# Expert tiles of 512 tokens in place of 384 in a fused conv and mixture-of-experts block

### Which function is being tuned?

```python
# x: (16, 64, 56, 56) float32
x = x + conv_ref(ln_c(x), ...)           # involution-like 7x7 convolution, kernels made per pixel
t = to_tokens(x)                         # 16 * 3136 = 50176 tokens of 64 channels
t = t + ffn_ref(ln_t(t), ...)
x = from_tokens(t, x)

def ffn_ref(x, Wg, bg, W1, b1, W2, b2):  # E = 8 experts, D = 64, H = 256
    top_w, top_i = top_k(x @ Wg + bg, 2)
    top_w = softmax(top_w)
    w_dense = sum(one_hot(top_i, E) * top_w[..., None], axis=1)
    for e in range(E):
        h = gelu(x @ W1[e] + b1[e], approximate=False)
        out = out + w_dense[:, e:e + 1] * (h @ W2[e] + b2[e])
```

### Which lines change?

A tile has four blocks of 128 rows in place of three, so every buffer and every operation of the expert stage over a tile is 512 columns wide, and four transposes and four scatters belong to a tile. The fixed number of tiles, derived from the tile's size, goes from 158 to 125. The 28 loads of the residual and the convolution's output come at every fourth tile in place of every fifth. The blank tails written at the end of the gating stage are 512 rows each.

```diff
--- before.py
+++ after.py
@@ -44,7 +44,7 @@
 BATCHES = CHUNKS // BATCH
 BB = BATCH * GROUP
 DUOS = E * (E - 1) // 2
-TILE_BLOCKS = 3
+TILE_BLOCKS = 4
 TILE = TILE_BLOCKS * P
 TILES = (TOKENS + DUOS * (TILE - 1)) // TILE
 TABLE = 2 * P
@@ -1401,7 +1401,7 @@
     BLK = HID // P
     DUAL = CHUNKS // 2
     CT = 3
-    sum_at = {5 * d + 4: d for d in range(DUAL)}
+    sum_at = {4 * d + 4: d for d in range(DUAL)}
 
     with ExitStack() as ctx:
         def sb(name, shape, dt=F32):
```

### What does the profiler show before the change?

The page is one execution under the profiler, slowest core; times in us unless marked ns, Lnnn a source line. Parts: engine busy times, 40 slices in busy tenths (PEclk is TensorE's granted clock), DMA queues, the critical chain, the costliest instruction groups (busy, mean ns, idle before and its releaser), DMA issues. The chain is left out here.

```text
span 2344.8 us, 33300 instructions
## 1 busy us (share of the span) xinstructions
PE 1944.7 (83%) x10208; PEld 1196.1 (51%) x10208; DVE 1509.8 (64%) x2687; ACT 826.4 (35%) x1540; POOL 944.0 (40%) x1011
## 2 busy tenths in 40 slices
PE   8976898979899999899999974308898988889955
PEld 5653444445555455554555444306566665556634
DVE  4444565657787968788788886615565666656634
ACT  4431121112222222222232223206566666666620
POOL 7101000000333422434223447745666667676750
PEclk9987999989999999999999985559999999999986
DMA  9967777777777777777777833138888888888749
GB/s 288 191 139 193 189 181 182 196 186 193 201 205 196 209 201 206 202 202 195 197 206 209 216 93 97 46 114 245 244 240 245 253 240 243 245 249 250 228 135 367
DMA packets 286759, 475.91 MB, mean 203 GB/s; under 512 B 118193, under 2 KB 190436, under 8 KB 263614
## 3 DMA queue, kind: packets, MB, share of 16 engines
q1 hardware_dynamic: 250013, 425.05, 67.5%
q0 software_dynamic: 30528, 34.27, 5.4%
q10 hardware_dynamic: 6048, 14.57, 1.7%
HBM read 392.67 MB, written 83.77 MB: 203 GB/s over the span
## 5 line engine op out<-in xcount | busy, mean ns | idle before, releaser
L969 POOL DMA_INDIRECT token_rows<-gate_rows,gate_index x392 | 410.6, 1048 | 964.5 <-DVE gate_index L1293 850.7
L1171 DVE TENSOR_TENSOR prod<-z_ps,r_all 119x896 f32<-119x896 f32 x512 | 544.5, 1084 | 168.0 <-PE z_ps L1084 144.7
L1503 POOL DMA_INDIRECT mixed<-exp_mix,exp_xt x474 | 470.2, 992 | 237.4 <-issue 126.9
L1088 PE MATMUL z_ps<-xq,band 112*119 112x448 f32 x1024 | 442.1, 569 | 40.4 <-DVE prod L1171 40.2
L1526 ACT ACTIVATE exp_hid<-exp_h_ps,exp_pack 128x384 f32<-128x384 f32 x632 | 345.3, 573 | 172.6 <-PE exp_h_ps L1569 169.3
L1088 PEld LDWEIGHTS z_ps<-xq,band 112*119 112x119 f32 x1024 | 185.8, 190 | 248.9 <-issue 182.3
L1569 PE MATMUL exp_h_ps<-exp_tok,exp_pack 128*128 128x384 f32 x1264 | 272.7, 360 | 20.8 <-issue 20.5
L1001 ACT ACTIVATE ob<-o_ps 128x448 f32<-128x448 f32 x64 | 34.8, 544 | 614.4 <-PE o_ps L1101 614.4
L1578 PE MATMUL exp_y_ps<-exp_hid,exp_pack 128*64 128x384 f32 x1264 | 242.9, 506 | 0.0
L1569 PEld LDWEIGHTS exp_h_ps<-exp_tok,exp_pack 128*128 128x128 f32 x1264 | 224.3, 197 | 28.7 <-issue 28.0
L1101 PE MATMUL o_ps<-prod,pick 119*32 119x448 f32 x2048 | 237.2, 556 | 0.8 <-DVE prod L1171 0.3
(11 more groups left out here) (205 smaller groups left out, 2117.8 us busy)
## 6 DMA issues: line engine op xcount, KB each, us to landing
xq<-xs SPq DMA_DIRECT2D x192, 896.0 KB
exp_pack<-packs SPq DMA_DIRECT2D x316, 321.5 KB
exp_xt<-token_rows SPq DMA_DIRECT2D x158, 120.0 KB
xs<-xpad SPq DMA_DIRECT2D x32, 448.0 KB, 5.8
co<-ob SPq DMA_DIRECT2D x64, 224.0 KB, 16.2
xin<-in_x_dram SPq DMA_DIRECT2D x8, 1568.0 KB, 11.9
merge_yt<-mixed ACTq DMA_DIRECT2D x28, 448.0 KB, 5.9
mixed<-exp_mix,exp_xt POOLq DMA_INDIRECT x474
```

The costliest lines, as they stand in the source:

```text
L969: pool.indirect_dma_start(out=token_rows[:, :], out_offset=bass.IndirectOffsetOnAxis(ap=index[b % RR][:, j:j + 1], axis=0), in_=rows[b % R ...
L1088: mm = nc.tensor.matmul(zt, band[t % BR][rows_in, at:at + MF], maps, start=True, stop=True)
L1171: nc.vector.tensor_tensor(prod[(NU * t + u) % PR][:, :, :].rearrange("p m (d x) -> p m d x", d=D), z_ps[(NU * t + u) % 3][0:MF, :, 0:CN].r ...
L1503: pool.indirect_dma_start(out=mixed[:, :], out_offset=bass.IndirectOffsetOnAxis(ap=xt[t % XT][:, j, ROW_ID:ROW_ID + 1].bitcast(U32), axis= ...
```

### How long did it take before?

| | before |
|---|---|
| time, median of 3 runs | 2344.5 us (2343.12 to 2347.75) |
| profiled execution: its time, its span | 2346.57 us, 2344.8 us |
| PE busy | 1944.7 us (83%) |
| DVE busy | 1509.8 us (64%) |
| ACT busy | 826.4 us (35%) |
| POOL busy | 944.0 us (40%) |
| scatters of the expert stage, first and last start | 1594.7 and 2265.0 us |
| granted TensorE clock, 1600 to 2200 us | 0.95 to 0.98 |

### Did it help?

Change in run time: -0.54%.

| | before | after |
|---|---|---|
| time, median of 21 runs each | 2347.75 us | 2334.26 us |
| ratio, with its 95% interval | | 0.9946 (0.9933 to 0.996) |
| profiled execution: its time, its span | 2346.57, 2344.8 us | 2337.99, 2336.2 us |
| first to last start of the expert stage's scatters | 670.3 us | 657.9 us |
| last scatter's start to the end of the span | 79.8 us | 84.3 us |

The change makes the kernel 0.54% faster, 13 us. One of the 21 runs after took 6458.7 us, in a slow state, and is left out of the ratio. In the two profiled executions the spans differ by 8.6 us: the scatters take 12.4 us less from the first to the last, the first one starts 0.7 us earlier, and what follows the last one takes 4.5 us more.

What follows compares the result with a forecast made beforehand. The prediction took loads as the bound before and GpSimd's scatters after: +33 us for added scatters, -50 for waiting removed, +6 for filling and tails, sum -11, so 2333 us, range 2316 to 2356 us.

Steps and rivals of the forecast that it cites:

- The scatter floor: Expert stage: GpSimd, issuing 500 scatters for 474, becomes the bound at 5.13 us a tile, 642 us in all, 33 us more.
- Some 12 us of the 62 will be left at the bursts: Expert stage: of about 62 us GpSimd idles beyond its own pace, most goes and some 12 stay at load bursts (-50).
- What holds it up is the loads: the bytes at 245 GB/s: Expert stage before: loads, 4.29 us a tile, hold GpSimd up; with 22 MB less they would need about 590 us.
- The strongest other side: Expert stage: waits behind 28 residual and convolution loads stay; only 26 added scatters and the fill count, giving 2383 us.
- Filling and tails, +6 us: Filling the expert pipeline with larger tiles costs perhaps 5 us more, the larger blank tails 1 us.

Runs made afterwards that it cites:

- run 158: Not a run label: part of "could run 158 tiles in 608 us", the pace of GpSimd's scatters for the 158 tiles of the kernel before.

### Why the prediction came true, and which part of its reason was wrong

**The main cause of the gain.** In the kernel before, the loads for the expert stage were asked for too late, by two limits of SyncE's queue that hid behind each other: its own work of 3.3 us a tile and 3.8 us for each large burst, and a ring of nine row buffers that come free only when scatters have landed. GpSimd's scatters, which could run 158 tiles in 608 us at 1.28 us each, took 671 us. With twelve row buffers the kernel before took 2329.9 us against 2350.4 us, without SyncE's two register reads a tile 2337.0 against 2348.8 us, and with both 2293.4 against 2341.0 us, 48 us less where the two single gains sum to 32 us; its scatters then took 619 us from first to last. The scatters' time from first to last tells the same: 18 us less with the buffers, 7 us without the reads, 52 us with both. Larger tiles ease both limits: 33 tiles fewer spare SyncE 33 x 3.3 = 109 us of work, and nine buffers hold a third more rows. Then the scatters themselves, 500 in place of 474, are the limit: GpSimd's waits for results, some 53 us before beyond its ordinary spacing, are gone, 26 scatters more cost 33 us, and longer scatters some 10 us more than before. So the scatters take 12 us less from first to last and the kernel 13 us less, where 11 us were forecast. How much each of the two limits gave back in the change itself no run tells apart.

**The scatter floor (right).** The forecast said that GpSimd would become the bound at 1.28 us a scatter, 642 us in all. After the change the scatters take 659 us, their own spacing being 1.32 us on average, since some last up to 1.78 us in place of 0.98 us. TensorE was put at 4.9 us a tile at most; it flows at 4.76 us. With one of four scatters left out of each tile the kernel took 2266.1 us, 68 us less, and stopped at TensorE's 4.76 us a tile. Deeper row buffers gave this kernel nothing (2331.8 us).

**"Some 12 us of the 62 will be left at the bursts" (right in size by luck).** 17 us are left over the floor, 659 less 642, but none of it is waiting at bursts: once the first tile is there, GpSimd never waits longer for a result than the 0.30 us that lie between any two scatters. Some 16 us of the 17 are scatters longer than 0.98 us, their mean being 1.013 us. Some 10 us of these come in the 20 scatters that start while VectorE adds the residual, and each of those ends 0.85 us after that addition. This stands in the traces; no run moved the additions.

**"What holds it up is the loads: the bytes at 245 GB/s" (wrong).** The forecast divided the traffic by the time, 1.05 MB and 4.29 us a tile, and read the quotient as a limit. The failed step is that one; SyncE's own work and the ring of row buffers do not occur in it. Taking away as many bytes as the change saves, with all DMAs left in place, gave 9 us with nine row buffers, ratio 0.9963 (0.9932 to 0.9995), and nothing beyond the twelve buffers with twelve (0.992 against 0.9907). With twelve buffers and less work for SyncE the DMA engines gave 271 GB/s at a busy share of 0.91, against 245 GB/s at 0.85 before. What held the kernel before was when the loads were asked for: SyncE's own work, 20.3 us for five tiles and a burst, and its waits for landed scatters, together 21.1 us in one such round, 4.23 us a tile. That the sum came out right is in part luck: the forecast needed only that the loads would fall behind the scatters, and SyncE's work shrinks with the number of tiles as the packs' bytes do.

Two register reads and their address work take SyncE 1.24 us a tile: 3.30 us from row load to row load with them, 2.06 us without. The Trainium skill, "DMA: Bandwidth & Descriptors", gives a floor of about 600 ns for a `tensor_load` in its section "Latency and other measured facts". If that is the instruction behind each of these reads, which the profile does not name, the traces agree with it. The same page of the Trainium skill, under "Issuing engines are not separate DMA queues", calls the time it takes a sequencer to initiate a DMA "usually small relative to the DMA itself". That may hold for each DMA here, at 0.33 to 0.60 us, and still the sum over a tile counts: with the register reads SyncE's work is 3.30 us a tile, and 4.06 us with the bursts, beside a scatter pace of 3.85 us.

**The strongest other side, "the waits behind the 28 bursts stay as long as they are" (its premise came true, its time did not).** ScalarE waited 68.1 us in 28 waits for rows before and 73.0 us in 28 after. The stops no longer reached the scatters. What fits is that TensorE now catches up between two bursts: it flows at 4.76 us a tile beside the scatters' 5.14 us, 1.5 us in four tiles, and stood idle for 1.6 us a burst (44.7 us in 600 us). Before it had 3.67 beside 3.85 us, 0.9 us in five tiles, and stood idle for 2.2 us a burst (61.3 us). That this is the reason was not tested by itself. GpSimd's waits for results fell from 72.7 to 11.3 us between 1600 and 2200 us.

**Filling and tails, +6 us (about right in sum, wrong in place).** The filling was put at 5 us; the first scatter came 37.9 us after the gating stage's last one started, 37.2 us before: 0.7 us. But what follows the last scatter takes 84.3 us in place of 79.8 us. Of these 4.5 us, 2.1 us lie between the last scatter and the merge's first load. The rows of the merge's loads, first those of the kernel after, then of the kernel before:

```profile
L1709 ACTq DMA_DIRECT2D merge_yt<-mixed x28: 326/326/1177, 2260.2 to 2319.6; - x28
```
```profile
L1709 ACTq DMA_DIRECT2D merge_yt<-mixed x28: 326/327/1071, 2271.2 to 2328.5; - x28
```

That is 8.3 us after the last scatter's start (2251.9 us) in place of 6.2 us (2265.0 us). The other kernels agree: 8.1 and 8.2 us in two others with tiles of 512 (with twelve row buffers, and with more register reads), 6.1 us in all five other kernels with tiles of 384. Why it is longer stays open. The other 2.4 us are in the merge itself, 76.0 us in place of 73.6 us to the end of the span; it took 73.4 to 75.9 us in kernels with tiles of 384 and 74.4 to 76.0 us in those with 512, so this may be chance. The granted clock does not tell the two apart there: TensorE has been idle and comes to the merge at the lower of its levels in both, 0.50 in the kernel after and 0.52 in the kernel before:

```profile
2240.00:2260.00 20.00, 0.00 (x0) 0.00 (x0) 0.00 (x0) 0.00 (x0) 9.88 (x11) 0.50 0.01 0
```
```profile
2260.00:2280.00 20.00, 4.48 (x22) 4.09 (x23) 2.37 (x3) 0.00 (x0) 4.81 (x5) 0.52 0.35 117
```

(Stretch; busy us of PE, weight loads, DVE, ACT, POOL; clock, DMA share, GB/s.)

### What carries over to other kernels?

A rate is a limit only if something shows that more was refused; before a stage is called bound by its bytes, read the queue that issues them, and add up its work for one tile, register reads included. Two limits in series hide each other: here, lifted alone, they gave 20 and 12 us, together 48 us, so a small gain from one does not clear it. A coarser tile is worth what its fixed work on the limiting engine was, less what rounding up adds on the next one: here 33 fewer rounds of SyncE's work against 26 more scatters.

### What did the runs show of the hardware?

- A register read from on-chip memory cost SyncE 0.55 us, and 0.62 us with its address work: two more a tile cost 1.1 us, two fewer and fixed addresses gave 1.24 us.
- A burst of six plain loads cost SyncE's queue 3.8 us, 0.6 us each, with sizes from 56 to 224 KB.
- Scatters of 128 rows are issued every 1.28 us at best and, where they are the limit, every 1.31 to 1.32 us on average.
- A scatter of GpSimd that starts while VectorE makes its 1.08 us addition over 128x896 elements ends no sooner than 0.84 us after that addition, so it took up to 1.85 us in place of 0.98 us (all ten kernels).
- With 128x512 tiles in place of 128x384, TensorE's period went from 3.67 to 4.76 us, 1.30 times for 1.33 times the columns.
